# Moving a one-column state copy from ScalarE to VectorE in a fused two-layer scan kernel

### What does this kernel compute?

```python
A_disc = jnp.exp(A[None, None] * dt[..., None])
B_disc = dt[..., None] * B[:, :, None, :]

def step(x, t):
    a_t, b_t, c_t, u_t = t
    x = a_t * x + b_t * u_t[..., None]
    y = jnp.einsum('bn,bhn->bh', c_t, x) + D * u_t
    return (x, y)
```

### Which lines change?

VectorE now copies the last column of a first half's state into `carry`, just ahead of that unit's product. Before, ScalarE made this copy ahead of the decay that overwrites the bank, and waited for it to finish. The scan's wait for `carry_done` in second halves stays, and the counts are the same.

```diff
@@ decay (ScalarE)
                 if n >= RING:
                     act.wait_ge(prod_done, n - RING + 1)
-                    before = (n - RING) % UNITS
-                    if before < UPB:
-                        nc.scalar.activation(carry[:, before:before + 1], xr[:, n % RING, BLK - 1:BLK], ACT.Copy)\
-                            .then_inc(carry_done, 1)
-                        act.wait_ge(carry_done, (n - RING) // UNITS * UPB + before + 1)
                 k = (c * NQ + q) * NSB + nb
@@ product (VectorE)
                 dve.wait_ge(scan_done, n + 1)
+                if j == 0:
+
+                    nc.vector.tensor_copy(carry[:, u:u + 1], xr[:, n % RING, BLK - 1:BLK]).then_inc(carry_done, 1)
                 nc.vector.tensor_tensor(out=prod[:, n % PROD, :], in0=xr[:, n % RING, :], in1=bc[:, 1, nb, :],
                                         op=ALU.mult).then_inc(prod_done, 1)
```

### What does the profiler show before the change?

How to read it: one execution, slowest core, us unless ns; L and a number is a source line. 1 busy time by engine, 2 the same in 40 slices (tenths; PEclk the granted TensorE clock), 3 DMA queues, 4 the chain that set the end, 5 groups by cost and what they waited for, 6 DMA issues and landing times.

```text
span 781.8 us, 11044 instructions
## 1 busy us (share of the span) xinstructions
PE 679.9 (87%) x3066; PEld 296.4 (38%) x3066; DVE 640.1 (82%) x836; ACT 581.4 (74%) x1289; POOL 586.5 (75%) x539
## 2 busy tenths in 40 slices
PE   4437559688979899999989999999899999898998
PEld 2111113224424444435424454334335543353573
DVE  3999798999888988889989998889899999972131
ACT  4775676698999965788999875898999747665630
POOL 2577698999879895797979896888988985943231
PEclk9997568889999999999999999999999999999999
DMA  9742246144424250536342524335141615000001
GB/s 323 194 135 59 80 106 137 30 137 104 111 47 111 58 140 19 127 90 150 79 93 74 132 57 92 102 92 151 28 112 55 162 30 132 15 13 1 1 1 54
DMA packets 40770, 71.04 MB, mean 91 GB/s; under 512 B 3907, under 2 KB 10374, under 8 KB 40710
## 3 DMA queue, kind: packets, MB, share of 16 engines
q1 hardware_dynamic: 38406, 66.15, 33.9%
q10 hardware_dynamic: 2304, 4.20, 1.4%
HBM read 32.06 MB, written 4.72 MB: 47 GB/s over the span
## 4 chain that ended last, share of the span: by engine, by line
PE 48%; ACT 19%; issue 12%; DVE 10%; POOL 9%; DMA 1%; ACTq 0%; DVEq 0%; SPq 0%; POOLq 0%
PE pa L1410 13%; POOL b_ring L995 5%; DVE xr L1187 4%; PE y L1492 4%; PE pz L1511 3%; PE px L1624 3%; PE px L1547 3%; PE pz L1507 2%; PE px L1620 2%; PE px L1544 2%; PE pz L1565 2%; ACT junk L686 2%; ACT xr L634 2%; DVE prod L1201 2%; PE px L1597 1%
## 5 line engine op out<-in xcount | busy, mean ns | idle before, releaser
L995 POOL TENSOR_TENSOR b_ring<-dtb,bc 128x512 f32<-128x512 f32 x256 | 323.9, 1280 | 39.3 <-DVE xr L1187 28.5
L634 ACT ACTIVATE xr<-dtb,small 128x512 f32<-128x512 f32 x256 | 176.4, 691 | 38.7 <-DVE prod L1201 29.9
L1187 DVE TENSOR_TENSOR_SCAN xr<-xr,carry,b_ring 128x512 f32<-128x512 f32 x128 | 163.9, 1281 | 13.1 <-ACT xr L634 12.9
L1187 DVE TENSOR_TENSOR_SCAN xr<-xr,b_ring 128x512 f32<-128x512 f32 x128 | 156.6, 1224 | 20.9 <-ACT xr L634 14.6
L1201 DVE TENSOR_TENSOR prod<-xr,bc 128x512 f32<-128x512 f32 x256 | 172.5, 674 | 0.8 <-PE y L1492 0.7
L1410 PE MATMUL pa<-wide,q_w 128*128 128x512 f16 (+1 forms) x384 | 98.1, 388 | 9.4 <-ACT th L668 3.1
L1014 POOL TENSOR_TENSOR hid_raw<-th,hid_raw 128x512 f16<-128x512 f32 (+1 forms) x48 | 55.4, 1157 | 42.2 <-ACT hid_raw L672 42.1
L1492 PE MATMUL y<-prod,small 128*32 128x512 f32 x512 | 74.6, 657 | 6.1 <-DVE prod L1201 6.1
L1410 PE MATMUL pa<-xh,q_up 128*128 128x512 f16 x128 | 51.9, 405 | 25.9 <-DVE th L1207 23.3
L1008 POOL TENSOR_TENSOR hid<-th,hid 128x512 f16<-128x512 f32 x48 | 55.6, 1159 | 23.6 <-ACT hid L659 23.6
L1221 DVE SCALAR_TENSOR_TENSOR th<-th,pa 128x512 f32<-128x512 f32 (+1 forms) x48 | 32.6, 679 | 39.8 <-ACT th L668 20.3
(11 more groups left out here) (199 smaller groups left out, 1254.2 us busy)
## 6 DMA issues: line engine op xcount, KB each, us to landing
bc<-bc_scratch SPq DMA_DIRECT2D x64, 256.0 KB, 3.1
dtb<-dt_sb SPq DMA_DIRECT2D x64, 256.0 KB, 4.3
dtb<-dtu SPq DMA_DIRECT2D x64, 256.0 KB, 4.8
xtok<-in_x_tok SPq DMA_DIRECT2D x8, 512.0 KB, 5.7
xc<-in_x_cm SPq DMA_DIRECT2D x8, 512.0 KB, 6.4
out_cm<-xc ACTq DMA_DIRECT2D x16, 256.0 KB, 2.1
wide<-in_w SPq DMA_DIRECT2D x2, 704.0 KB, 12.0
hid_raw<-in_w_up SPq DMA_DIRECT2D x1, 1024.0 KB, 7.8
```

Source lines behind the costliest of these rows:

```text
L634: nc.scalar.activation(xr[:, n % RING, :], dtb[:, 0, slot, :], ACT.Exp, scale=a_neg[:, k:k + 1]).then_inc(a_done, 1)
L995: nc.gpsimd.tensor_tensor(out=b_ring[:, n % BRING, :], in0=dtb[:, 1, slot, :], in1=bc[:, 0, nb, :], op=ALU.mult).then_inc(b_done, 1)
L1187: nc.vector.tensor_tensor_scan(out=bank, data0=bank, data1=b_ring[:, n % BRING, :], initial=carry[:, v:v + 1] if j else 0.0, op0=ALU.mult, ...
```

### How long did it take before?

| What | Value |
|---|---|
| Median of 3 runs | 784.89 us (782.34 to 785.0) |
| The profiled execution, its time and its span | 783.38 us, 781.8 us |
| TensorE matmul, busy | 679.9 us (87%) |
| VectorE, busy | 640.1 us (82%) |
| GpSimd, busy | 586.5 us (75%) |
| ScalarE, busy | 581.4 us (74%) |
| Granted TensorE clock, mean | 0.962 |
| ScalarE's copies into `carry` | 128, median 161 ns, from 46.1 to 620.3 us |
| VectorE idle ahead of the scan, ended by the decay | 27.5 us, 33 times |

### Did it help?

The edit saved 0.81% of the run time.

With the copies on VectorE the kernel took 777.27 us (median of 5 runs, 776.71 to 779.02), against 784.48 us for the kernel before (5 runs, 782.34 to 785.0). The ratio is 0.9919, with a 95% interval of 0.9902 to 0.9936: faster by 0.8%.

A forecast was written before the change was run, and what follows sets the result against it. It took ScalarE, the fullest engine in the last three first halves, as the limit, with VectorE and TensorE close behind: 784.9 us less 7 us (about 2.3 us in each of three first halves) gives 778 us, range 768 to 789 us.

The forecast's parts named there:

- ScalarE is the fullest engine in the last three first halves, so its relief counts there: In batches 1 to 3, ScalarE is busy 92 to 95% of 70 to 80 us stretches; it gives up 7.0 us each.
- A third of the relief becomes time: In each of three first halves, about 2.3 us of ScalarE's 7.0 us shortens the kernel, 7 us in all.
- The size of a copy on either engine: Per copy in first halves, ScalarE loses 0.22 us and VectorE 0.08 us: 7.0 and 2.6 us for each first half.
- No new wait arises on VectorE: Ahead of the product, the copy waits for nothing that the product did not wait for already; no added wait.
- VectorE sets the pace after all, so every copy counts, 10 us more: Rival: ScalarE's gain becomes idle time and all 128 copies lengthen the kernel to 795 us; slower by over 0.5% had 0.16.
- Little in batch 0, because ScalarE is far from full there, and 2.3 us in each of the three later first halves: By first half: little gain in the first batch, about 2.3 us in each of the other three, 7 us together.

### Why was the prediction right, and which steps missed?

The main cause: in the halves where the copies stood, time in ScalarE's queue held the kernel up, and the change took 25.0 us out of it, 0.19 us for each of 128 copies with the wait behind it. Of these, about 10 us are time of the kernel: with no copies on either engine it took 773.05 us against 783.06 us with ScalarE's, and with both engines copying the ratio to the kernel before was 1.0048, against 0.9919 with VectorE's alone. VectorE's copies take a part back: 3.8 us beside ScalarE's (1.0024 to 1.0072), and 3.0 us without them, which is within the noise. That leaves the measured ratio of 0.9919, 784.48 us to 777.27 us. The forecast was 778 us.

- **ScalarE is the fullest engine in the last three first halves, so its relief counts there.** That ScalarE's time counts was right, but the reason given for it was not enough. ScalarE was busy for 92 to 95% of the three stretches read, the fullest engine only in the first of them and 0.2 us behind TensorE's matmuls in the other two; over the whole last half, of which the stretch left out the start, it was the least busy of the four compute engines, 73.0 of 81.0 us. What shows that its time counts is a run: an unrelated copy on ScalarE behind the decay, where it lengthens no way from product to decay and holds the queue for the same 0.19 us, gave a ratio of 1.0020 (1.0005 to 1.0035), so 7.9 of the 10.1 us came back.
- **A third of the relief becomes time.** No row gave the third; it was a guess, and that it came near is in part luck. It was meant net of VectorE's copies: gross it was 10 of 25.0 us, two fifths, and net 6.4 us (0.81% of 784.9) against the 7 us forecast. ScalarE's busy time fell by 18.9 us and the span by 5.8 us, so it sat idle for 13.1 us more; of these, 8.9 us are a longer wait for the product (29.9 us at the decay and 10.4 us at the copy before, 49.2 us at the decay after).
- **The size of a copy on either engine.** Both were set too high, from single places in the trace: 0.22 us on ScalarE, where the median is 0.19 us and the sum 25.0 us instead of 28 us; and 0.08 us on VectorE, where the product started 0.05 us behind the copy and the sum is 6.9 us instead of 10 us. The 0.08 us came from a copy ahead of a smaller instruction, of 128x128.
- **No new wait arises on VectorE.** This held: in the trace after, VectorE stood still ahead of a copy only once, for 0.4 us on TensorE, for which it had waited twice ahead of the product before (0.7 us).
- **VectorE sets the pace after all, so every copy counts, 10 us more.** This was the way to the slower side, and it did not happen: without VectorE's copies the ratio was 0.9881 (0.9839 to 0.9922), 3.0 us below the change and not 6.9 us.
- **Little in batch 0, because ScalarE is far from full there, and 2.3 us in each of the three later first halves.** The later ones came to 2.1, 2.7 and 1.0 us, so the last was sized at more than twice what it gave. In batch 0 the step missed, and the sum of 0.4 us fits by luck: its first half, with ScalarE 66% busy, became 3.2 us shorter, the most of all four, and its second 2.8 us longer. The unrelated copy of the same 0.19 us brought that first half back to 85.5 us, of 86.2 before and 83.0 after, so ScalarE's queue time counts there too; why it does at 66% is not shown. The longer second half goes with the clock. Over seven traces, with the same 268 matmuls in that half, it took 73.8 to 74.3 us where the granted clock in it was 0.93, 74.4 to 74.5 at 0.91, 76.2 at 0.89 and 76.6 at 0.87, which fits a loss by the clock but doesn't show one. Leaving batch 0 as before gave 0.9928 (0.9904 to 0.9951), too close to 0.9919 to tell what batch 0 is worth.

What stays open is a share of ScalarE's 10.1 us. The old copy was followed by a wait for its own end, ahead of the decay; with it back beside VectorE's copies the ratio was 1.0048, and with the same occupied time behind the decay 1.0020, 0.28% apart with intervals that overlap. In the traces of these two the first halves add up to 335.7 and 335.9 us, which gives that wait no share; what differs is batch 0's second half, 76.2 and 74.5 us. That is one execution each. The old copy without its wait was not tried. Open too is what VectorE's copies cost without ScalarE's: in single traces the first halves add up to 323.4 us without any copies and to 323.9 us with VectorE's.

### What carries over to other kernels?

Price a small instruction by the distance from its start to the start of the next one in the queue, in the very place where it will stand, and not by its own length: here 0.19 us on one engine and 0.05 us on the other, for the same column. Busy shares are only a first hint of where it pays: over the whole span ScalarE was 74% busy, less than VectorE, and 92 to 95% in three stretches with copies, but the half that gained most, 3.2 us, had it busy for 66%. Expect to be paid for part of the relief only: even with no copy on either engine, 10 of 25.0 us came back. Test both prices apart, by taking the work from both engines and by giving it to both, and test occupied time apart from the wait, by an unrelated instruction of the same length in the queue.

### What did the runs show of the hardware?

A one-column copy out of PSUM takes about the same length on both engines, 0.15 us on VectorE and 0.16 us on ScalarE, but costs VectorE's queue 0.05 us and cost ScalarE's 0.19 us. On VectorE the product started 0.10 us ahead of the copy's end; on ScalarE the decay, which waited for the copy's semaphore, started 0.03 us behind it.

A copy in SBUF on ScalarE held its queue for 0.19 us at 118 columns and for 0.23 to 0.24 us at 168, with no wait behind it. The Trainium skill, in "ScalarE: Activation LUTs", section "What ACT_TABLE_LOAD costs", gives 186 ns + 0.833 ns per column for an activation with immediate scale and bias, of which about 93 ns overlap with the next; as an estimate that is 191 and 233 ns for these two. The traces agree.

The prices of the two engines' copies added up within the noise (10.0 and 10.1 us on ScalarE, 3.0 and 3.8 us on VectorE), which is as large as VectorE's prices.
